# Depthwise halves in three pieces, a new order around them, and two of four results on GpSimd

**Profiler page.** The page is one execution under the profiler, slowest core; times in us unless marked ns, Lnnn a source line. Parts: engine busy times, 40 slices in busy tenths (PEclk is TensorE's granted clock), DMA queues, the critical chain, the costliest instruction groups (busy, mean ns, idle before and its releaser), DMA issues.

```text
span 256.2 us, 3452 instructions
## 1 busy us (share of the span) xinstructions
PE 206.8 (81%) x1349; PEld 128.1 (50%) x1349; DVE 210.7 (82%) x264; ACT 108.6 (42%) x179; POOL 88.5 (35%) x70
## 2 busy tenths in 40 slices
PE   1003899799999999991993994999999999999920
PEld 1002678478878888780441442444454445444500
DVE  2599878994699659999999776799889999993842
ACT  2516897314886293315069513832173125111100
POOL 0847999915500340005949121460000700210000
PEclk9999999999999999997698899799999999999995
DMA  7999300000050720000000499988322221869697
GB/s 190 226 229 188 101 3 0 0 9 4 4 188 12 135 54 0 3 0 1 0 0 3 62 197 235 232 201 127 69 47 49 46 46 38 140 180 210 184 240 209
DMA packets 12996, 24.73 MB, mean 97 GB/s; under 512 B 6690, under 2 KB 7732, under 8 KB 11828
## 3 DMA queue, kind: packets, MB, share of 16 engines
q1 hardware_dynamic: 9716, 19.58, 34.4%
q10 hardware_dynamic: 3264, 4.93, 8.6%
HBM read 6.16 MB, written 4.72 MB: 42 GB/s over the span
## 4 chain that ended last, share of the span: by engine, by line
DVE 39%; PE 21%; DMA 10%; ACT 10%; POOL 8%; SPq 7%; issue 3%; ACTq 1%; DVEq 0%; POOLq 0%
PE psum L936 16%; DVE psum L1107 9%; DVE acc L1107 9%; POOL kt L539 7%; DVE xt_u L1128 6%; DMA out_dram<-r_sb 4%; PE psum L879 3%; ACT cst L686 3%; DMA x_sb<-in_x_dram 3%; SPq L470 2%; SPq L454 2%; DMA ht<-hp 2%; DVE x_sb L1029 2%; DVE small L984 1%; DVE r_sb L1164 1%
## 5 line engine op out<-in xcount | busy, mean ns | idle before, releaser
L936 PE MATMUL psum<-xt_u,cv_t 128*128 128x470 f16 (+5 forms) x540 | 112.5, 367 | 13.2 <-DVE xt_u L1128 9.2
L936 PEld LDWEIGHTS psum<-xt_u,cv_t 128*128 128x128 f16 x540 | 52.1, 100 | 64.2 <-issue 15.0
L879 PE MATMUL psum<-kt,xt_u 128*128 128x280 f16 (+14 forms) x648 | 75.6, 274 | 1.9 <-POOL kt L539 1.8
L1107 DVE SCALAR_TENSOR_TENSOR psum<-xh_t,dwc,psum 128x2304 f32<-128x2304 f32 (+2 forms) x45 | 66.3, 1499 | 2.3 <-ACT psum L713 1.5
L879 PEld LDWEIGHTS psum<-kt,xt_u 128*128 128x128 f16 x648 | 59.1, 99 | 16.4 <-POOL kt L539 2.6
L733 ACT ACTIVATE kt<-psum,small 128x480 f32<-128x480 f32 (+1 forms) x20 | 14.7, 734 | 61.3 <-PE psum L936 61.3
L1107 DVE SCALAR_TENSOR_TENSOR acc<-xh_t,dwc,acc 128x2304 f32<-128x2304 f32 (+2 forms) x15 | 22.4, 1533 | 4.2 <-ACT acc L713 4.0
L671 ACT ACTIVATE r_sb<-psum,small 128x480 f32<-128x480 f32 (+1 forms) x20 | 12.0, 638 | 28.1 <-PE psum L879 28.1
L582 POOL TENSOR_TENSOR hp<-kt 128x1152 f32<-128x1152 f32 x3 | 7.9, 2636 | 46.4 <-DMA kt<-kt 46.4
L857 PE MATMUL psum<-cst,xh_t 128*128 128x128 f32 x72 | 13.3, 314 | 4.8 <-POOL xh_t L532 3.5
L1164 DVE SCALAR_TENSOR_TENSOR r_sb<-ht,r_sb 128x1152 f32<-128x1152 f32 (+1 forms) x8 | 9.3, 1206 | 8.4 <-DMA r_sb<-x_sb 8.3
(11 more groups left out here) (126 smaller groups left out, 205.4 us busy)
## 6 DMA issues: line engine op xcount, KB each, us to landing
ht<-hp SPq DMA_DIRECT2D x16, 288.0 KB, 5.9
kt<-kt ACTq DMA_DIRECT2D x12, 288.0 KB, 4.5
r_sb<-x_sb SPq DMA_DIRECT2D x12, 288.0 KB, 6.3
out_dram<-r_sb SPq DMA_DIRECT2D x12, 288.0 KB, 4.8
x_sb<-in_x_dram SPq DMA_DIRECT2D x8, 288.0 KB, 7.7
x_sb<-in_x_dram SPq DMA_DIRECT2D x4, 576.0 KB, 16.3
cvw<-in_L_conv_cv_w_dram SPq DMA_DIRECT2D x1, 576.0 KB, 19.0
x_sb<-x_sb SPq DMA_DIRECT2D x2, 288.0 KB, 5.0
```

Of the source, the lines that this page charges most:

```text
L879: last = pe.matmul(o[:, lo - r0:hi - r0, c0:c1], xt[:, xs, t % 2, n, :], src[:, lo - ROWS[a][0]:hi - ROWS[a][0], :], start=(first and (xs, ...
L936: last = pe.matmul(o[:, h0 - r0:h1 - r0, c0:c1], cv_t[:, ws, t, :], u[:, b % 2, us, h0 + dr:h1 + dr, c0 + dc:c1 + dc], start=(t == TAP_ORD ...
L1107: return dve.scalar_tensor_tensor(rows, tap_in(b, t)[:, g0:g1], tap_w(t), rows, ALU.mult, ALU.add)
```

**Old kernel.**

| | before |
|---|---|
| median of 3 runs (lowest to highest) | 258.3 us (256.62 to 259.56) |
| the profiled execution's own time, its span | 257.98 us, 256.2 us |
| TensorE busy | 206.8 us (81%) |
| VectorE busy | 210.7 us (82%) |
| ScalarE busy | 108.6 us (42%) |
| GpSimd busy | 88.5 us (35%) |
| mean granted clock of TensorE | 0.959 |
| last convolution matmul ends | 243.2 us |
| chain that ended last, by engine | DVE 39%, PE 21%, DMA 10%, ACT 10%, POOL 8% |

**Computes.**

```python
# x: (4, 32, 96, 96) float32
x = x + splat(gn(x))      # 4 patches of 48x48 an image, each pixel spread by its own 21x21 gaussian
x = x + wavelet(gn(x))
# wavelet, an image at a time:
#   ll, ch, cv, cd = haar(x)             # 4 subbands of 48x48, 128 channels in all, transposed
#   t = depthwise_3x3(t) + bias          # 9 taps a channel
#   t = conv_3x3(pointwise_1x1(t))       # the kernel fuses the two weights
#   t = gelu(t)
#   out = inverse_haar(t)                # sums and differences of the subbands, times 0.5
```

**Modification.** The last tap and the two halves of an image's depthwise sum go in three pieces of 16 rows. For image 0 VectorE makes the low halves before the residual of tile (2, 1) and not after it. ScalarE clears the splat banks 3 and 4 of the last tile after image 0's high halves, and TensorE starts the convolution without waiting for these two. ScalarE runs image 0's first GELU ahead of the squares of part (2, 1). SyncE sends the subbands of tile 2 ahead of the second moments. GpSimd computes the whole results of images 0 and 1, with the factor 0.5 as an instruction of its own; VectorE keeps those of images 2 and 3.

```diff
+PARTS = 3
-        NEED = [-(-min(r1 + 1, PATCH) // DR) for _, r1 in GROUPS]
+        NEED = [-(-min(r1 + 1, PATCH) * PARTS // PATCH) for _, r1 in GROUPS]
+        POOL_RESULTS = 2
+        def columns_back(eng, b):
+            kb = piece(k1[b % 2], b)
+            k2b = k2[:, 0:4 * quarter(b) * PATCH].rearrange("p (x n) -> p x n", x=2)
+            for dc, op in enumerate((ALU.add, ALU.subtract)):
+                ins = eng.tensor_tensor(k2b[:, dc].rearrange("p (h r w) -> p r h w", r=2, w=PATCH),
+                                        kb[:, 0:4:2].rearrange("p r (h w) -> p r h w", w=PATCH),
+                                        kb[:, 1:4:2].rearrange("p r (h w) -> p r h w", w=PATCH), op)
+            return ins
...
             subbands(1)
+            subbands(2)
             moments(1)
-            subbands(2)
             subbands(3)
...
+            def result(b):                                  # gpsimd
+                pool.wait_ge(k1_done, b + 1)
+                if b == 0:
+                    pool.wait_ge(tpad_left, B)
+                    pool.wait_ge(tpad_right, B)
+                else:
+                    pool.wait_ge(res_done, b)
+                link(columns_back(pool, b))
+                link(pool.tensor_scalar(k2, k2, 0.5, None, ALU.mult))
+                pool.wait_ge(x1_in[b], 64)
+                for dc in range(2):
+                    xv = r_sb[:, b % 2, :].rearrange("p (h w) -> p h w", w=W)[:, :, dc:W:2]
+                    k2b = k2[:, SUB * dc:SUB * (dc + 1)].rearrange("p (h w) -> p h w", w=PATCH)
+                    ins = pool.tensor_tensor(xv, k2b, xv, ALU.add)
+                ins.then_inc(res_done, 1)
...
-            first_sums(0)
-            for b in range(1, B - 1):
+            for b in range(POOL_RESULTS):
                 first_sums(b)
+                result(b)
+            first_sums(2)
...
-            for g in range(1, NG):
-                clip_low(3, g)
+            clip_low(3, 1)
+            clip_low(3, 2)
             depth_hi(0)
+            clip_low(3, 3)
+            clip_low(3, 4)
             tap0(1)
             squares(2, 0)
+            gelu_back(0, range(1))
             squares(2, 1)
-            gelu_back(0, range(1))
...
-            pe.wait_ge(relu_done, TILES * NG)
+            pe.wait_ge(relu_done, TILES * NG - 2)
...
             def finish_depth(b):
-                for g in range(ND + 2):
-                    if g < ND:
+                for g in range(PARTS + 1):
+                    if g < PARTS:
                         last_tap(b, g)
-                    if g >= 2:
-                        depth_lo(b, g - 2)
+                    if g:
+                        depth_lo(b, g - 1)
...
-            for g in range(ND):
+            for g in range(PARTS):
                 last_tap(0, g)
-            residual(2, 1)
-            for g in range(ND):
+            for g in range(PARTS):
                 depth_lo(0, g)
             gelu_bias()
+            residual(2, 1)
             residual(3, 0)
             residual(3, 1)
...
-            result(0)
-            for b in range(1, B):
-                result(b)
+            for b in range(POOL_RESULTS, B):
+                last_sums(b)                                # first sums, columns_back, 0.5*k2 + residual
```

More of the change, by code:

```diff
@@ L393, in halves @@
         def halves(b, g):
-            return u[:, b % 2, :, DR * g:DR * (g + 1), :]
+            return u[:, b % 2, :, 2 * DR * g:2 * DR * (g + 1), :].rearrange("p s (g h) w -> p s g h w", h=DR)
         def tap_w(t):
@@ L563, in normalise_subbands @@
                 if b >= 2:
-                    pool.wait_ge(dw_done, ND * (b - 1))
+                    pool.wait_ge(dw_done, PARTS * (b - 1))
                 out_, in_, scale, bias = norm_subbands(b, 0)
@@ L695, in normalise_subbands @@
                 if b >= 2:
-                    act.wait_ge(dw_done, ND * (b - 1))
+                    act.wait_ge(dw_done, PARTS * (b - 1))
                 out_, in_, scale, bias = norm_subbands(b, 1)
@@ L711, in tap0 @@
                     if b >= 2:
-                        act.wait_ge(u_lo_done, ND * (b - 1) + g + 2)
+                        act.wait_ge(u_lo_done, PARTS * (b - 1) + g // 2 + 1)
                     act.activation(depth(b)[:, g:g + 2], tap_in(b, 0)[:, g:g + 2], ACT.Identity, scale=tap_w(0),
@@ L721, in depth_hi @@
                     act.wait_ge(cv_done, NG * (b - 1))
-                for g in range(ND):
-                    act.wait_ge(dw_done, ND * b + g + 1)
-                    act.activation(halves(b, g)[:, 0], depth(b)[:, g], ACT.Copy).then_inc(u_hi_done, 1)
+                for g in range(PARTS):
+                    act.wait_ge(dw_done, PARTS * b + g + 1)
+                    act.activation(halves(b, g)[:, 0], depth(b)[:, 2 * g:2 * g + 2], ACT.Copy).then_inc(u_hi_done, 1)
             def gelu(b, groups):
@@ L925, in convolve @@
                     n = NG * b + g
-                    pe.wait_ge(u_lo_done, ND * b + NEED[g])
+                    pe.wait_ge(u_lo_done, PARTS * b + NEED[g])
                     if n >= 2:
@@ L961, in _ @@
             pe.wait_ge(low_in, 48)
-            pe.wait_ge(u_lo_done, ND * B)
+            pe.wait_ge(u_lo_done, PARTS * B)
             for (h0, h1), bank in zip(LOW, bank_low):
@@ L1120, in last_tap @@
             def last_tap(b, g):
-                add_tap(b, TAPS - 1, g, g + 1).then_inc(dw_done, 1)
+                add_tap(b, TAPS - 1, 2 * g, 2 * g + 2).then_inc(dw_done, 1)
             def depth_lo(b, g):
-                dve.wait_ge(u_hi_done, ND * b + g + 1)
+                dve.wait_ge(u_hi_done, PARTS * b + g + 1)
                 rows = halves(b, g)
-                dve.tensor_tensor(rows[:, 1], depth(b)[:, g], rows[:, 0], ALU.subtract).then_inc(u_lo_done, 1)
+                dve.tensor_tensor(rows[:, 1], depth(b)[:, 2 * g:2 * g + 2], rows[:, 0],
+                                  ALU.subtract).then_inc(u_lo_done, 1)
@@ L1130, in finish_depth, with last_sums @@
             def finish_depth(b):
-                for g in range(ND + 2):
-                    if g < ND:
+                for g in range(PARTS + 1):
+                    if g < PARTS:
                         last_tap(b, g)
-                    if g >= 2:
-                        depth_lo(b, g - 2)
-            def result(b):
+                    if g:
+                        depth_lo(b, g - 1)
+            def last_sums(b):
                 kb = piece(k1[b % 2], b)
[L1141 to L1146, removed]
+                dve.wait_ge(yp_in[b], 64)
+                dve.wait_ge(res_done, b - 1)
+                yb = piece(yp[b % 2], b)
+                if b == B - 1:
+                    dve.tensor_tensor(kb[:, 0:2], yb[:, 0:4:2], yb[:, 1:4:2], ALU.add)
+                link(dve.tensor_tensor(kb[:, 2:4], yb[:, 0:4:2], yb[:, 1:4:2], ALU.subtract))
@@ L1147, in result @@
                 if b < B - 1:
                     dve.wait_ge(k1_done, b + 1)
[L1149 to L1158, removed]
+                dve.wait_ge(res_done, b)
@@ L1159, in result @@
+                ins = columns_back(dve, b)
                 link(ins)
                 dve.wait_ge(x1_in[b], 64)
+                k2b = k2[:, 0:4 * quarter(b) * PATCH].rearrange("p (x n) -> p x n", x=2)
                 xr = r_sb[:, b % 2, 0:4 * quarter(b) * PATCH].rearrange("p (h w) -> p h w", w=W)
```

**Estimate beforehand.** The prediction took TensorE's convolutions and their idle gaps as the bound, image 1's start setting the end. From 258.3 us it took 9 for image 1's earlier start and 4.8 at the end: 244.5 us, range 240.5 to 249.5.

**Outcome.** The kernel now needs 4.0% less time.

| | before | after |
|---|---|---|
| median of 4 runs (lowest to highest) | 258.93 us (256.62 to 260.24) | 248.42 us (247.51 to 249.41) |
| ratio, 95% interval | | 0.9604 (0.9519 to 0.969) |
| the profiled execution's own time, its span | 257.98, 256.2 us | 247.72, 245.9 us |
| TensorE / VectorE busy | 206.8 / 210.7 us | 206.1 / 191.1 us |
| ScalarE / GpSimd busy | 108.6 / 88.5 us | 107.1 / 123.7 us |

The span is 10.3 us shorter: 4.0 us until the last convolution matmul, 6.3 us behind it. The first two timelines answer to the earlier trace rows: VectorE around image 0's low halves and the wait for the second moments (the sums from which the second normalisation is worked out), and GpSimd (start, length, instructions, idle before and its releaser).

What follows compares the result with a forecast made beforehand.

Steps and rivals of the forecast that it cites:

- the wait for the last reload: End of kernel: the wait for the r_sb reload that ended at 246.5 us goes; with earlier last results, 4 to 5 us.
- One instruction of blocking: VectorE's three residuals after image 0's low halves: done at 126.5 us, with one GpSimd instruction of blocking kept.
- The taps of image 1: VectorE's depthwise work of image 1: starts from 126.5 us in place of 132.4, 5.9 us earlier.
- the price of the second moments: VectorE before image 1: moments sent 9 us earlier cost about 1.5 us of waiting and not 2.6.
- the last tap and the halves: VectorE's last tap and halves ahead of image 1's convolution: about 1 us gained.
- Whatever brings image 1 forward brings the end forward: TensorE: images 2 and 3 follow without a gap, so an earlier image 1 means an earlier end.
- the order of the low halves and the first GELU: Front of kernel: earlier low halves and first GELU help start image 1 near 151 us in place of 160.13, 9 us.
- The rival: GpSimd's two results also block VectorE's depthwise taps, adding 22 us, about 266 us; slower was given 0.03.
- the 13 us of the forecast: GpSimd at the end: results 0 and 1 take some 13 us each.

**Why the prediction was right, and which step missed.**

**The outcome.** Forecast were 244.5 us, 240.5 to 249.5, and a clear gain; measured 248.42 us against 258.93. Direction and range held, the gain was 10.5 us and not 13.8. The profiled executions differ by 10.3 us: 4.0 until the last convolution matmul, where 9 were forecast, and 6.3 behind it, where 4.8 were.

**The main cause is the end of the kernel: two of four results moved from VectorE to GpSimd, worth about 6 of the 10.5 us.** The step was that the stores and reloads of the two residual buffers come early, so the wait for the last reload goes and the last results start 1 us after the last convolution, worth 4.8 us. In the profile the stretch from the last convolution matmul to the end shrank from 13.0 to 6.7 us. With only the results of images 0 and 1 back on VectorE, the changed kernel took 255.28 us (ratio to the kernel before 0.9861, against 0.9604): 6.7 us are lost again, and its chain was again a store, a reload and an add in turn. In its profiled run 5.8 us more than in the changed kernel lie behind the last convolution matmul; 2.0 us lie ahead of it, where VectorE waited 7.49 us for the second moments and not 5.41. The step was right and a little small. The last results start 0.5 us after the last convolution, not 4.7 (243.16 to 247.89), which is 4.2 us. And 2.1 us more come behind them: from the last result to the end it is 2.8 us, 4.9 before, when SyncE's part of the final stores stood behind the stores of the residual buffers until 252.2 us.

**The low halves were blocked by GpSimd, and moving them freed VectorE.** They took 2.7 us in place of 11.5; put back behind the residual that releases GpSimd, and nothing else changed, the same three instructions took 7.56 us. One instruction of blocking was allowed for in the residuals; the last residual took 3.98 us beside GpSimd, 1.55 before. The taps of image 1 were forecast to start at 126.5 us and started at 126.64. The rule that fits is in the Trainium skill, SBUF — State Buffer, "Who interferes with whom": a VectorE instruction with two SBUF inputs contends with a GpSimd instruction that reads SBUF, and the lock is exclusive. The rows agree, and so do the taps: they read one tensor from SBUF and one from PSUM, and they were not slowed beside GpSimd (last paragraph of this part).

**The step that failed is the price of the second moments.** They were to be sent 9 us earlier and to cost 1.5 us of waiting in place of 2.6. They cost 5.41 us, 3.9 more than forecast. The squares that they carry were done at 133.2 us, 9.6 us earlier, but the change also puts the subbands of tile 2 ahead of the moments in SyncE's queue, and GpSimd finished these at 133.5, so the moments went out at 138.8, 4.1 us earlier and not 9. The first two of the four subband issues took 0.54 and 0.60 us; the third and fourth took 1.97 and 1.91 us (288 KB each), the four moment DMAs behind them 4.75 us and not the 2.49 that they took with nothing ahead, and the last needed 2.54 us more to land. With only the moments put ahead again the wait vanished and the kernel took 243.26 us. So image 1 started at 154.9 us, not at 151. The rest of that step came out: the taps began 5.7 us earlier (5.9 forecast), and the last tap and the halves gave 2.3 us.

**Two misses cancel, and that the distance from forecast to measured median is 3.9 us too is luck.** "Whatever brings image 1 forward brings the end forward" held TensorE's clock at nothing: image 1 started 5.2 us earlier, but its first group of matmuls took 9.0 us at a mean granted clock of 0.68, and 7.8 us at 0.79 before, so the last convolution matmul ended only 4.0 us earlier. The end of the kernel gave 1.5 us more than forecast. With the moments first the kernel came out 1.2 us under the forecast.

**What the early low halves are worth depends on that queue.** With the low halves of image 0 put back behind the residual the kernel took 247.11 us, with the moments' place put back as well 247.72: no loss against 248.42. Only with the moments first do the early low halves pay, 243.26 against 247.72. As the change was made, this part of it gains nothing.

**With the low halves late, the gain at image 1 comes from the number of pieces.** The forecast gave 9 us at image 1 to the order of the low halves and the first GELU; 5.2 came. With the order of low halves and moments put back (247.72 us), ScalarE's old order as well changed nothing clear of noise (248.09 us; ratios 0.9551 and 0.9569): image 1 started 1.0 us later, and TensorE's clock gave it back behind that start. Six pieces instead of three cost 5.6 us by the ratios (252.88 us, 0.9767), of which 4.3 us show at image 1's start once the 1.1 us by which that run was already late is taken off. Blocked by GpSimd, six pieces take 11.57 us and three 7.55. The residuals behind them win nearly all of that back, as they are then blocked less (1.14 and 1.54 us, not 2.93 and 3.45). Yet the GELU bias, which VectorE works out between the low halves and those residuals, comes 4 us earlier with three pieces, with it ScalarE's squares and the moments that VectorE waits for. That is shown for the late low halves; with early ones, where GpSimd blocks none of them, six pieces weren't tried, nor was ScalarE's old order.

**The rival fell.** If GpSimd's two results blocked the depthwise taps the time was to be 266 us. Eleven tap instructions take 20.81 us beside image 0's result, and 20.80 with that result back on VectorE. GpSimd's result did take longer than the 13 us of the forecast, 16.6 us, but it lay off the chain that ended last.

**What to carry to other kernels.**

An order change pays through the wait that ends last: freeing 5.8 us on VectorE brought nothing while a small DMA that it waits for stood behind four large ones in a queue, so follow a new start time through every queue to the next wait, and put the small transfer that gates an engine ahead. Buffers that must be stored before they are reloaded form a chain of their own at the end of a kernel; an idle engine that starts this chain early can pay even where it is slower: GpSimd took 16.6 us for a result that took VectorE 5.3, and the kernel gained about 6. Where two engines block each other instruction by instruction, a few long ones can lose less than many short ones, here 7.55 us in three and 11.57 in six.

**What the runs showed that was not expected.**

**Issuing a DMA can hold the queue for 2 us.** In the changed kernel, the chain of waits on SyncE:

```profile
134.07 0.60 SPq L453
...
134.72 1.97 SPq L453
136.70 0.04 issue
136.74 1.91 SPq L453
...
139.63 2.04 SPq L440
```

The last is a transfer of 7.5 KB, 0.6 us with nothing ahead of it. What holds the queue, no run here tells.

**GpSimd's multiplication by 0.5 is dear.** Over 2304 elements a partition it took 6.07 us; GpSimd's normalisation instructions over 1152 elements, one multiplication and one addition, took 1.35 us each. Image 0's result so took 16.6 us (5.23 + 6.07 + 5.30), not 13. It lay off the chain here. Why the form costs so much was not tested.

**TensorE's clock takes back part of the gain, and not always the same.** Busy time by stretch, with the granted clock behind the five engines and the share and rate of the DMAs behind that; first the changed kernel, then the one with the moments first:

```profile
118.50:126.50 8.00, 7.97 (x33) 3.40 (x33) 8.00 (x8) 7.53 (x12) 4.69 (x2) 0.79 0.00 1
...
147.50:154.90 7.40, 0.01 (x1) 0.00 (x0) 7.33 (x6) 2.29 (x3) 2.11 (x5) 0.69 1.03 242
154.90:163.90 9.00, 8.97 (x33) 3.62 (x33) 7.54 (x7) 5.47 (x6) 6.53 (x3) 0.68 0.97 208
```

```profile
117.70:145.00 27.30, 27.29 (x142) 13.21 (x142) 26.95 (x24) 15.98 (x31) 22.30 (x12) 1.00 0.38 80
145.00:150.80 5.80, 0.00 (x1) 0.00 (x0) 5.73 (x6) 2.29 (x3) 0.95 (x1) 0.76 0.99 224
150.80:159.00 8.20, 8.19 (x33) 3.40 (x33) 6.74 (x7) 5.50 (x6) 4.66 (x4) 0.76 1.04 225
```

The clock has two levels, 1.00 (2.4 GHz) and half of it; a number between is a mean over both. At 1.00 such a group of 33 matmuls takes 6.3 us (117.7 to 124.0 us in the second kernel). After 7.4 us of idling it took 9.0 us at a mean of 0.68, after 5.8 us 8.2 us at 0.76, so the changed kernel lost 0.8 us once more there. The length of the idling does not explain it: with the low halves and the moments both put back (247.72 us) it was 5.0 us, and the group took 9.1 us at 0.68. Ahead of image 0 both kernels idled 1.91 us, yet one shows 0.79 in the group behind it and the other 1.00; no run here tells why.
